# Two attention layers on one core: head 0's transposes stand ahead of the next slot's scores

### Which function is being tuned?

```python
x_norm = group_norm(x, gamma, beta)
q, k, v = split(einsum('bchw,oc->bohw', x_norm, w_qkv) + b_qkv)      # layer 0: 8 heads
attn = softmax(einsum('bhcn,bhcm->bhnm', q, k) * hd ** -0.5)
out = einsum('bhnm,bhcm->bhcn', attn, v)
x = x + einsum('bchw,oc->bohw', out, w_proj) + b_proj
# layer 1: the same with one head, other weights and eps 1e-6
```

### Which lines change?

TensorE transposes unit 2d (the slot's head 0) first, and computes the scores of slot d+1 after it. Nothing else moves, and the sequences of the other engines are the same.

```diff
                 for d in range(SLOTS):
+                    transposes(b * T_BATCH + 2 * d, att(b, 2 * d), 2 * d)
                     if d + 1 < SLOTS:
                         scores0(b, d + 1)
-                    transposes(b * T_BATCH + 2 * d, att(b, 2 * d), 2 * d)
                     for f in BETWEEN[d]:
                         fill(b, f)
                     transposes(b * T_BATCH + 2 * d + 1, att(b, 2 * d + 1), 2 * d + 1)
```

### What did one profiled run look like?

One profiled execution on the slowest core, in us unless ns is written; L12 is line 12 of the kernel. 1 busy time (PEld: TensorE's weight loads), 2 busy tenths in 40 slices (PEclk: granted clock), 3 DMA queues, 4 the chain that ended last, 5 costly groups with the idle time before them and its releaser, 6 DMA issues.

```text
span 3361.5 us, 49248 instructions
## 1 busy us (share of the span) xinstructions
PE 3262.4 (97%) x20136; PEld 2550.6 (76%) x20136; DVE 1892.0 (56%) x2752; ACT 1334.9 (40%) x2251; POOL 588.6 (18%) x651
## 2 busy tenths in 40 slices
PE   8999999999999999999999999999999999999989
PEld 6776887768877688777887778777787767877668
DVE  4466446664466645666356663666536665466643
ACT  1455224552255422554235531455324552245521
POOL 0124001240022300233002320024100240012300
PEclk8999999999999999999999999999999999999999
DMA  8122212131122202223022130221203212121010
GB/s 310 61 58 65 87 51 79 54 101 50 66 72 73 86 38 90 56 70 108 19 91 70 57 110 13 88 70 57 107 16 101 64 51 104 45 76 39 26 50 32
DMA packets 87469, 240.60 MB, mean 72 GB/s; under 512 B 26832, under 2 KB 37328, under 8 KB 77008
## 3 DMA queue, kind: packets, MB, share of 16 engines
q1 hardware_dynamic: 87248, 237.46, 21.3%
HBM read 205.68 MB, written 29.66 MB: 70 GB/s over the span
## 4 chain that ended last, share of the span: by engine, by line
PE 89%; ACT 5%; issue 3%; DVE 2%; DMA 1%; POOL 0%; POOLq 0%; SPq 0%; DVEq 0%; ACTq 0%
PE ops L588 21%; PE tps L676 14%; PE sps L632 14%; PE ops L689 13%; PE sps L664 12%; PE sps L588 8%; ACT pr L898 3%; PE sps L602 2%; PE tps L588 2%; PE sps L574 1%; PE sps L727 1%; ACT p_even L906 1%; DMA wv_place<-wv_split 1%; PE tps L567 1%; DVE pt L1160 1%
## 5 line engine op out<-in xcount | busy, mean ns | idle before, releaser
L1144 DVE TENSOR_REDUCE nmax<-sps 128x1 f32<-128x1024 f32 x512 | 603.0, 1219 | 462.3 <-PE sps L664 453.1
L898 ACT ACTIVATE pr<-sps,nmax 128x1024 f32<-128x1024 f32 x576 | 639.7, 1119 | 355.8 <-DVE nmax L1351 298.0
L676 PEld LDWEIGHTS tps<-idn,pr 128*128 128x128 f32 x4608 | 516.0, 141 | 154.8 <-issue 115.4
L676 PE MATMUL tps<-idn,pr 128*128 128x128 f32 x4608 | 614.0, 276 | 14.0 <-ACT p_even L906 8.2
L1423 POOL TENSOR_TENSOR ob<-osum,rb 64x256 fp32r<-64x256 f32 x240 | 205.8, 857 | 2358.2 <-ACT osum L922 2349.2
L664 PE MATMUL sps<-kq 64*128 64x512 f32 x3072 | 425.3, 408 | 57.7 <-ACT pr L898 56.5
L664 PEld LDWEIGHTS sps<-kq 64*128 64x128 f32 x3072 | 275.2, 184 | 183.0 <-issue 142.6
L588 PE MATMUL sps<-kq,xn 128*128 128x512 f32 x1536 | 362.7, 393 | 0.0
L588 PEld LDWEIGHTS sps<-kq,xn 128*128 128x128 f32 x1536 | 284.8, 188 | 57.3
L588 PE MATMUL ops<-xn,wqk 128*128 128x512 f32 x1152 | 296.3, 401 | 0.0
L588 PE MATMUL ops<-pt,v 128*128 128x256 f32 (+1 forms) x1536 | 271.3, 337 | 0.0
(11 more groups left out here) (126 smaller groups left out, 3602.1 us busy)
## 6 DMA issues: line engine op xcount, KB each, us to landing
rb<-inverse_sums SPq DMA_DIRECT2D x144, 256.0 KB, 3.8
pt<-m_split SPq DMA_DIRECT2D x16, 2048.0 KB, 7.9
wqk<-wqk_split SPq DMA_DIRECT2D x31, 1024.0 KB, 4.8
y<-in_x SPq DMA_DIRECT2D x8, 2048.0 KB, 7.8
out_x<-y SPq DMA_DIRECT2D x64, 256.0 KB, 2.1
wp<-wp_split SPq DMA_DIRECT2D x30, 512.0 KB, 4.6
trow<-in_x SPq DMA_DIRECT2D x28, 512.0 KB, 4.0
xa<-in_x SPq DMA_DIRECT2D x7, 2048.0 KB, 7.7
```

The costliest lines, as they stand in the source:

```text
L676: last = nc.tensor.transpose(tps[h][:, j * P:(j + 1) * P], pr[:, i % 2, (4 * h + j) * P:(4 * h + j + 1) * P], idn[:])
L898: nc.scalar.activation(pr[:, i % 2, :], sps[unit[0]][:], ACT.Exp, bias=nmax[:, i % 4:i % 4 + 1], accum_out=rsum[:, i // GRP % 2, col:col + ...
L1144: op.tensor_reduce(out=nmax[:, i % 4:i % 4 + 1], in_=src[:], axis=AX.X, op=ALU.max, negate=True).then_inc(maxed, 1)
```

### How long did it take before?

| | before |
|---|---|
| median of three runs | 3357.95 us |
| the profiled execution: its time, its span | 3363.74 us, 3361.5 us |
| TensorE busy | 3262.4 us (97%) |
| VectorE busy | 1892.0 us (56%) |
| ScalarE busy | 1334.9 us (40%) |
| scores (L664) waited for the exponential (L898) | 56.5 us, 40 times |
| transposes (L676) idle before them, all causes | 14.0 us |
| granted TensorE clock | 0.993 |

### What happened to the run time?

Slower: a run takes 2.1% more time than it did.

The kernel became slower: 3429.53 us (median of four runs, 3421.24 to 3433.96) against 3357.4 us, a ratio of 1.0208 with a 95% interval of 1.0184 to 1.0233: 70 us by the ratio, 72 us between the two medians.

The account below looks back on a forecast made before the run. The prediction took TensorE to bound layer 0, hardly ever idle except in 32 slots with nothing behind. Its terms, 22 - 8 + 4 = +18 us, gave 3376 us (+0.5%), range 3364 to 3389 us.

Parts of the forecast that it names:

- The wait turns into a longer one for the copy: Layer 0's four slots a batch with nothing behind: transposes wait for VectorE's copy, +0.7 us in 32 slots, +22 us.
- Slots 2, 4 and 30, with no work between their two groups of transposes, lose a 0.34 us wait: Layer 0, slots 2, 4 and 30: scores cover the wait for ScalarE's copy, 24 times, -8 us.
- A batch starts later, as the second half of the transposes waits for layer 1's last residual: Batch start: tps' second half frees late, scores start +0.7 us seven times, less one early start, +4 us.
- In the other slots the copy ends in time, and they cost nothing.: Layer 0's slots with a projection or P-v product, 6.2 us or more: copy ends in time; no term in the sum.
- TensorE's clock.: TensorE's granted clock in layer 0: the forecast claimed nothing about it and gave it no term.
- The rival of the forecast: Layer 0: copy holds transposes no longer than exponential held scores, about 3325 us; faster by over 0.2% had chance 0.06.

### Why was the prediction wrong?

The forecast was 3376 us (3364 to 3389), slower; the kernel took 3429.53 us. The direction was right and the forecast change a quarter of the measured one. The main cause of the measured outcome is the wait that it named, together with a price of that wait that it left out. In the four slots a batch in which neither a projection nor a P-v product follows the second transposes, TensorE now waits 1.97 us for VectorE's copy of the unit before, 32 times, where it had waited 1.45 us for an exponential: a slot takes 6.41 us and not 5.71. Behind 12 of these waits its clock falls to half. With the change made in slots 23 to 31 alone, where these slots lie, the kernel took 50 us more than before; with VectorE's copy put ahead of its eviction the changed kernel took 3386.97 us, 43 us less than with the change as it was.

Step by step:

- *The wait turns into a longer one for the copy, and the slot grows from 5.71 to about 6.4 us, +22 us.* Right: 6.41 us, and 0.08 us behind it, +25 us. (Its own addends, 0.9, 1.70 and 4.14, make 6.74 us and not 6.85 for the end of the copy. The first was 1.02 us in the changed kernel, which brings the sum to 6.86.)
- *Slots 2, 4 and 30, with no work between their two groups of transposes, lose a 0.34 us wait, -8 us.* Right: 7.62 to 7.19 us, 24 times, -10 us.
- *A batch starts later, as the second half of the transposes waits for layer 1's last residual, +4 us.* Right: from the last projection ahead of it to slot 0's fill a batch takes 7.14 and not 6.36 us, seven times, +5.5 us. Not foreseen was the batch's end: there TensorE waited 4.1 us in all, and not 0.9, for the load of the weights of v, +3 us. Why this load lands later is not shown.
- *In the other slots the copy ends in time, and they cost nothing.* This step failed. The copy did end in time, and no wait came up; but the sum carried the groups' durations over to a new order as if the hand-over between them were free. Transposes hand over to 64-row scores in 0.96 to 1.02 us, to a projection in 0.79 to 0.85 us. That is 0.11 us in 11 slots a batch and 0.14 to 0.18 us in 12, +24 us in all. With the transposes moved in slots 1 to 22 alone, where nothing new waits, the kernel took 3373.04 us, 13 us more than before, and the spacings give 13 us.
- *TensorE's clock.* The forecast had no term for it and gave no reason for that, and this failed too. Behind 12 of the 32 waits of 1.97 us the granted clock fell to 0.50 (1.2 GHz) for some 3.4 us, which made the kernel 1.5 us longer each time, 18 us in the profiled execution. Behind the 1.45 us waits of before it fell in none. With the copy put ahead, the waits were 1.36 us and the clock stayed at 1.00; with the old order and its wait lengthened to 1.98 us, it fell six times.

The terms as measured in the profiled executions, from the first scores to the end: 25 + 24 - 10 + 5.5 + 3 + 18, less 1 us at the kernel's first slot, where TensorE waited 2.6 us for an exponential and not 3.8, make 64.5 us, against 64.3 us. The medians are 72 us apart, since three of the four runs took 6 to 13 us more than the profiled one; their granted clock was 0.985 to 0.987, not 0.989, which fits more falls, but they have no trace. The rival of the forecast, a gain of 33 us if the copy held TensorE no longer than the exponential, came nowhere near: even with the copy ahead of the eviction the slot took 5.81 us, 0.10 us more than before the change.

The Trainium skill's page "TensorE: Matmul & The Clock Gate", section Part 1, says that the half clock is the default and that activity releases the full one. The trace agrees that idle time precedes a fall, 1.96 us of it ahead of the fall at 1525 us, and that the full clock comes back while TensorE works without a pause.

### What carries over to other kernels?

A group of work moved into another group's wait gains only if what it needs itself is ready there; here it needed a buffer whose eviction stands last in another engine's slot, and the question to ask is what that engine does between the new start and that eviction. Before durations are carried to a new order on TensorE, read the start-to-start spacing of each pair of neighbours in it, above all between full-array and 64-row or 64-column work: 0.11 to 0.18 us in each of 184 slots cost as much (24 us) as the longer wait in 32 (25 us). And price a wait on TensorE by more than its length: half a us more on 32 waits of 1.45 us brought 18 us of lower clock in the changed kernel and 9 us in the kernel before with its wait lengthened.

### What did the runs show of the hardware?

- The granted clock fell to 0.50 behind single waits of 1.96 to 1.98 us between stretches of dense work, in 12, 13 and 6 of 32 in three kernels, and never behind 32 waits of 1.36 us or 32 of 1.45 us in the same place. One fall made the kernel about 1.5 us longer. Why only some of the long waits are followed by a fall stays open.
- Eight transposes hand over to a 128 x 128 projection in 0.79 us (0.85 us where they stand behind 64-row scores), to a 64-column product in 0.96 us, and to 64-row scores in 0.96 us behind a projection and 1.02 us behind a 64-column product.
